# A four-layer macaron network in one kernel: GpSimd's set-up work is moved within four kinds of stages

### What is the reference?

```
x = x + 0.5 * L0_ffn(layernorm(x));  x = x + L0_attn(layernorm(x));  x = x + 0.5 * L0_ffn(layernorm(x))
x = x + 0.5 * L1_ffn(layernorm(x));  x = x + L1_attn(layernorm(x));  x = x + 0.5 * L1_ffn(layernorm(x))
... the same with L2 and L3
```

### What was edited?

GpSimd's set-up work stays the same in kind, and is placed otherwise:

- pick is built in the block of the constants, behind the unit matrix and the causal mask (and a drain), and no more in the block of the first norm.
- In the experts the clearing of tok waits until the first group of the turned norm is copied.
- In the linear attention the filling of val waits for all normalised tiles of VectorE. The two additions over 16 tiles become eight over four tiles: the first, ob to group 0, waits for the last square; then in each of the first four turns of the tile loop beta is added to one group of k.x, and ob to the next group of k.xn. The spreading of the first two tiles comes before them. VectorE no longer waits for the addition ahead of its first mask but, ahead of each read_output, for the group of its tile.
- In the gated attention the clearing of cols waits for the normalised tiles; the low part of wv comes next; ident16 and mask16 are made behind it.

```diff
-def constants(k, x_dram, load=None):
+def constants(k, x_dram, load=None, build=None):
...
+            if build is not None:
+                nc.gpsimd.drain()
+                build()
... in ProductKeys
-            @block.gpsimd
-            def _(pool):
-
-                pool.wait_ge(n_.affine.sem, n_.affine.at(1))
+            def build():
                 for at in range(0, P, PK_K):
                     rows = slice(at, at + PK_K)
                     own = k.ident[rows, rows].unsqueeze(1 + (at // PK_K + 1) % 2).to_broadcast([PK_K, PK_K, PK_K])
                     nc.gpsimd.tensor_tensor(self.pick[rows, :, :], own, own, ALU.mult)
... in experts_ffn, GpSimd
+            pool.wait_ge(copied.sem, copied.at(1))
             nc.gpsimd.memset(tok[:], 0.0).then_inc(cleared.sem, 1)
... in favor_attention, GpSimd
+            def add_row(to, row, g):
+                xs = to[:, g * GT:(g + 1) * GT, :]
+                return nc.gpsimd.tensor_tensor(xs, xs, row[:].unsqueeze(1).to_broadcast([P, GT, P]), ALU.add)
...
-            nc.gpsimd.memset(val[:], 0.0)
             nc.gpsimd.drain()
             for h in range(G):
                 nc.gpsimd.memset(own[part(h), h:h + 1], 1.0)
                 nc.gpsimd.drain()
+
+            pool.wait_ge(n_.xn_ready.sem, n_.xn_ready.at(NT - NG))
+            nc.gpsimd.memset(val[:], 0.0)
+            nc.gpsimd.drain()
             nc.gpsimd.memset(val[:, :, :, D:D + 1], 1.0).then_inc(set_up.sem, 1)
...
-            nc.gpsimd.tensor_tensor(k.xn[:], k.xn[:], ob[:].unsqueeze(1).to_broadcast([P, NT, P]), ALU.add).then_inc(biased.sem, 1)
-            nc.gpsimd.tensor_tensor(k.x[:], k.x[:], beta[:].unsqueeze(1).to_broadcast([P, NT, P]), ALU.add)
-            nc.gpsimd.drain()
             for n in range(SLOTS - 1):
                 spread_values(n)
+            pool.wait_ge(squared.sem, squared.at(2 * NG))
+            add_row(k.xn, ob, 0).then_inc(biased.sem, 1)
             for n in range(NT):
+                if n < NG:
+                    add_row(k.x, beta, n)
+                    if n + 1 < NG:
+                        add_row(k.xn, ob, n + 1).then_inc(biased.sem, 1)
                 if n + SLOTS - 1 < NT:
                     spread_values(n + SLOTS - 1)
... in favor_attention, VectorE
             def read_output(n):
+                dve.wait_ge(biased.sem, biased.at(n // GT + 1))
                 dve.wait_ge(out.sem, out.at(n + 1))
...
-            dve.wait_ge(biased.sem, biased.at(1))
             mask(0)
... in decay_heads, GpSimd
-            nc.gpsimd.tensor_copy(ident16[:], k.ident[:])
+            pool.wait_ge(n_.xn_ready.sem, n_.xn_ready.at(NT - NG))
             nc.gpsimd.memset(cols[:], 0.0)
             nc.gpsimd.drain()
+            pool.wait_ge(wv_high_ready.sem, wv_high_ready.at(1))
+            nc.gpsimd.tensor_tensor(wv_low[:], wv[:], wv_high[:].bitcast(FP32), ALU.subtract).then_inc(wv_low_ready.sem, 1)
+
+            nc.gpsimd.tensor_copy(ident16[:], k.ident[:])
             nc.gpsimd.affine_select(mask16[:].rearrange("p (g n) -> p g n", g=GT), ...).then_inc(tables.sem, 1)
-            pool.wait_ge(wv_high_ready.sem, wv_high_ready.at(1))
-            nc.gpsimd.tensor_tensor(wv_low[:], wv[:], wv_high[:].bitcast(FP32), ALU.subtract).then_inc(wv_low_ready.sem, 1)
```

More of the change, by code:

```diff
@@ L357, in load @@
                 sp.dma_start(self.up[:], up.rearrange("(c p) d -> p c d", p=P)).then_inc(loaded.sem, 16)
-            constants(k, x_dram, load)
+            def build():
+                for at in range(0, P, PK_K):
+                    rows = slice(at, at + PK_K)
+                    own = k.ident[rows, rows].unsqueeze(1 + (at // PK_K + 1) % 2).to_broadcast([PK_K, PK_K, PK_K])
+                    nc.gpsimd.tensor_tensor(self.pick[rows, :, :], own, own, ALU.mult)
+            constants(k, x_dram, load, build)
             block = inner.enter_context(nc.Block())
@@ L1887, in favor_attention @@
     set_up.passed(1)
-    biased.passed(1)
+    biased.passed(NG)
     for sig in (var_ready, std_ready, rstd_ready):
```

### What does the profiler show before the change?

How to read it: one execution, slowest core, us unless ns; L and a number is a source line. 1 busy time by engine, 2 the same in 40 slices (tenths; PEclk the granted TensorE clock), 3 DMA queues, 4 the chain that set the end, 5 groups by cost and what they waited for, 6 DMA issues and landing times. The chain is left out here.

```text
span 2198.4 us, 35931 instructions
## 1 busy us (share of the span) xinstructions
PE 1845.2 (84%) x11912; PEld 1450.3 (66%) x11943; DVE 1670.5 (76%) x4281; ACT 1171.9 (53%) x2203; POOL 1066.4 (49%) x922
## 2 busy tenths in 40 slices
PE   4888877968888889978997997996996589999856
PEld 3666664746666667756776885765884467777734
DVE  6989975779998787766777776676777956777787
ACT  3777754337777665534555653334554156666432
POOL 4899861228999656542654763400664321111022
PEclk9999999989999989987997998998998789999977
DMA  4000000000000024405442542002541010000000
GB/s 125 1 1 1 1 4 9 3 1 1 1 1 1 1 76 128 119 13 126 132 118 50 146 128 64 1 0 35 137 126 34 0 50 1 2 1 1 1 1 20
DMA packets 57474, 91.47 MB, mean 42 GB/s; under 512 B 8696, under 2 KB 19768, under 8 KB 57168
## 3 DMA queue, kind: packets, MB, share of 16 engines
q1 hardware_dynamic: 57296, 89.25, 14.7%
HBM read 87.34 MB, written 1.88 MB: 41 GB/s over the span
## 5 line engine op out<-in xcount | busy, mean ns | idle before, releaser
L1047 POOL TENSOR_TENSOR unit_hid_low<-unit_hid,unit_hid_high 128x512 fp32r<-128x512 f32 x272 | 353.1, 1299 | 273.4 <-ACT unit_hid_high L1223 273.2
L806 DVE SCALAR_TENSOR_TENSOR pk_chosen<-bank,pk_least,pk_sums 128x1024 f32<-128x1024 f32 x256 | 325.1, 1272 | 44.9 <-issue 36.0
L670 ACT COPY pk_sums<-bank 128x1024 f32<-128x1024 f32 x256 | 261.0, 1021 | 124.2 <-PE bank L568 123.9
L568 PE MATMUL bank<-pk_pick,pk_sim_both 128*128 128x512 f32 x512 | 191.0, 455 | 105.9 <-DVE pk_chosen L806 105.8
L484 POOL TENSOR_TENSOR pk_chosen<-pk_chosen 128x1024 f32<-128x1024 f32 (+1 forms) x126 | 265.7, 2112 | 13.9 <-DVE pk_chosen L806 13.9
L1104 PE MATMUL bank<-unit_x_high,units_high 128*128 128x512 f32 x544 | 222.5, 409 | 17.1 <-ACT unit_gact L1216 6.7
L1105 PE MATMUL bank<-unit_x_low,units_high 128*128 128x512 f32 x544 | 218.3, 401 | 0.0
L1106 PE MATMUL bank<-unit_x_high,units_low 128*128 128x512 f32 x544 | 217.8, 400 | 0.0
L1223 ACT CAST unit_hid_high<-unit_hid 128x512 fp32r<-128x512 f32 x272 | 166.8, 613 | 60.0 <-DVE unit_hid L1374 31.7
L568 PEld LDWEIGHTS bank<-pk_pick,pk_sim_both 128*128 128x128 f32 x512 | 78.9, 193 | 164.4 <-DVE pk_chosen L806 127.8
L1216 ACT ACTIVATE unit_gact<-bank,units_small 128x512 f32<-128x512 f32 x136 | 93.7, 689 | 104.2 <-PE bank L1106 102.9
(11 more groups left out here) (419 smaller groups left out, 4478.9 us busy)
## 6 DMA issues: line engine op xcount, KB each, us to landing
unit_comb<-comb_dram SPq DMA_DIRECT2D x136, 256.0 KB, 3.3
unit_comb<-comb_dram SPq DMA_DIRECT2D x272, 128.0 KB, 3.1
raw<-in_geglu_units SPq DMA_DIRECT2D x3, 774.0 KB, 6.3
raw<-in_swiglu_units SPq DMA_DIRECT2D x3, 768.0 KB, 9.3
dh_w<-in_de_w SPq DMA_DIRECT2D x1, 1024.0 KB, 6.1
out_x<-x_res SPq DMA_DIRECT2D x1, 1024.0 KB, 5.1
raw<-in_geglu_units SPq DMA_DIRECT2D x1, 967.5 KB, 9.9
raw<-in_swiglu_units SPq DMA_DIRECT2D x1, 960.0 KB, 12.0
```

The lines of the kernel that those rows point to most:

```text
L568: ins = nc.tensor.matmul(sums_ps[:, 2 * b + e, :], both[:, i % 2, h, :], pk.pick[:, e * PK_K // 2:(e + 1) * PK_K // 2, :].rearrange("p i j ...
L670: nc.scalar.copy(sums_sb[:, b, :].rearrange("p (e n) -> p e n", e=2), sums_ps[:, 2 * b:2 * b + 2, :]).then_inc(sums_out.sem, 1)
L806: nc.vector.scalar_tensor_tensor(chosen[:, h, :].rearrange("p (e n) -> p e n", e=2), sums_ps[:, 2 * b:2 * b + 2, :], least2[:, i % 2, h:h ...
L1047: nc.gpsimd.tensor_tensor(hid_low[:, i % HB, :], hid[:, i % HB, :], hid_high[:, i % HB, :].bitcast(FP32), ALU.subtract).then_inc(hidden.se ...
```

### How fast was the old version?

| | us |
|---|---|
| runs, median of 3 | 2201.78 (2200.39 to 2205.2) |
| profiled execution | 2200.24 |
| its span in the trace | 2198.4 |

### Did it help?

New time over old: 0.994, so faster.

The median is 2189.3 us (2189.16 to 2192.41, five runs) against 2204.54 for the kernel before in the same comparison (2200.39 to 2205.2): a ratio of 0.994, 95% interval 0.9925 to 0.9954, so 0.5 to 0.75% faster, or 13.2 us of 2205 with an interval from 10.1 to 16.5. The prediction was 2192.6 (2187.5 to 2197.5). The profiled execution took 2189.16 us; its span is 11.0 us shorter than that in the earlier trace rows, where 9.2 was forecast.

What follows compares the result with a forecast made beforehand. VectorE's normalising at block heads was taken to be held by GpSimd instructions. Gains 4.85 + 2.3 + 0.8 + 1.2 + 0.1 - 0.1, say 9.2, took the profiled 2200.24 to 2191.0; 1.54 for the median gave 2192.6 us (2187.5 to 2197.5).

Steps and rivals of the forecast that it cites:

- Picks, 4.85: First norm: without picks beside it, simw runs 4.85 us earlier, the norm hidden behind PE's folds up to a 10.7 start.
- Rival 2: Program head not hidden: VectorE starts past 10.7, all 4.85 us gone at a start of 15.6, giving 2197.4; chance 0.05.
- Memset of the experts' tokens, 0.77 x 3: Experts: additions of epsilon fall from 0.94 to 0.175 us in three of four calls, together 2.3 us gained.
- What was queued behind it, 0.4 x 2: Expert calls with new weights: 0.76 us gained, 0.35 lost by a held group 2 normalisation; net 0.4 each, 0.8 together.
- Memset of val, 1.2: Linear attention's head: addition of epsilon takes 0.175 instead of 1.44 us, gaining 1.2 us; bounds 0.5 and 1.3.
- Rows added in pieces, 0.1: Linear attention: squares no longer held by row additions, gain 0.1 us, far bound 1.38; pieces cost the token loop 0.
- rival 1: Linear attention: the row pieces hold VectorE among the tokens, 3.4 us come back, giving 2196.0; chance 0.10.
- The gated attention's tables, loss 0.1: Gated attention's head: pick_scores ends 1 us later, exponential hardly later; loss 0.1 us, bounds loss 1.1 and gain 0.13.
- The clock: TensorE's rises to 2.4 GHz aren't tied to the work: 2 us either way over five stages, nothing added to the sum.
- the stages gain at their heads and lose it at their ends: Sign that the forecast is wrong, in any stage: it would mean the clock or a transfer; no size given.
- The chance of faster: Whole kernel: chance 0.90 of being faster by more than 0.2%, that is below 2197.4 us.

Runs made afterwards that it cites:

- e8: Changed kernel with leave_low(0), in the two expert calls with new weights, waiting until group 2 is normalised; 2192.59 us, ratio 0.9931 to the kernel before.
- e2: Changed kernel with the picks put back beside the first norm; 2198.35 us, ratio 0.9956 to the kernel before.
- e6: Changed kernel with the four picks built twice; simw 6.96 us later, span of its one execution 2201.46 us.
- e9: Changed kernel with the gated attention's tables built as before; 2190.1 us, ratio 0.9926 to the kernel before.
- e12: Kernel before with only the linear attention's two row additions, still whole, put behind the eighth square; 2201.78 us, ratio 0.998 to the kernel before.
- e4: Kernel before with only the linear attention's part of the change; 2198.1 us, ratio 0.9967 to the kernel before.
- e5: Kernel before with only the gated attention's tables moved; 2207.51 us, ratio 1.001 to the kernel before.

### Why was the prediction right, point by point?

- **Picks, 4.85.** Right in size and reason: simw 4.94 us earlier, median -4.6 alone. The picks in 7.71 us, the start at 9.96, the limit at 10.85 where 10.7 was said. Rival 2 is excluded as the change stands, with 0.89 us of slack.
- **Memset of the experts' tokens, 0.77 x 3.** Right at the heads: epsilon in 0.175 us four times; PE's first project came 0.75 us earlier in the second call, which has no new weights, and 0.15 later in the fourth, where nothing was expected. By the length of whole stages the gain lay otherwise (0.2 and 1.0 us in these two), for which no cause is shown.
- **What was queued behind it, 0.4 x 2.** The held normalisation of group 2 came as said, at the place said, and cost nothing: the two calls gained 1.75 and 1.48 in all, so 0.98 and 0.71 beside the 0.77, not 0.4. The failed step is "so it loses about 0.35 us, and as PE is busy without a gap there": `e8` frees the instruction and moves PE by 0.02 to 0.04 us.
- **Memset of val, 1.2.** The first square came 1.08 us earlier (7.82 to 6.74) and the first mask 1.23. Right by the milestones of this pair; in `e2`, `e6`, `e8` and `e9`, with the same code in this stage, the square came at 7.2 to 7.3 and the mask at 45.1 to 45.2, so only half of it is left there.
- **Rows added in pieces, 0.1.** The step that failed, by its size: "that is the far bound. But they also need ScalarE's exponentials ... I take 0.1". Its rows were from an execution where beta's row had landed late. Against that execution 0.1 holds. Against the median it is 4.4 us (`e12`), and by the first mask over 5 in the other five profiles with before's code in this stage. The bound of 1.38 us was none: it took the place of the addition, set by a load's landing 0.8 us behind the first square's start, for fixed. The right bound asks what happens when that load lands an us sooner: the addition's whole 4.5 us in front of PE's first maps. The new wait and the pieces among the token tiles cost nothing, as said; rival 1 is refuted: in the whole token loop of the changed kernel the masks last 1.21 to 1.23 us and the additions of read_output 0.28 to 0.29, as before. The reason given, that one SBUF input is enough to be safe, is too wide: the normalising of the earlier trace rows has one such input and was held. The mask and read_output read PSUM.
- **The gated attention's tables, loss 0.1.** pick_scores and az came later as said, by 0.9 us (az at 15.01 to 15.21 in the profiles with the new order, 14.13 to 14.20 with the old). That the exponential doesn't feel az was right too: it starts 1.1 us or more behind it in every profile, and in `e4` it is late without a late az. What failed is the step "ScalarE's table load begins before az is there and ends at 1782.03": it took the load, the read of the values in front of it and PE's gates for fixed in time. They came 1.11 us later, at a granted clock of 0.63 where before had 0.75. If the new order brings that on, the term is the 1.2 us of the stage means and lies beyond the stated bound of 1.1; the ranges overlap (338.05 to 340.47 us with the old order, 337.36 to 341.01 with the new), so this stays open.
- **The clock.** 10.1 us less at 1.2 GHz between the two profiles, and 2.1 us of span more than the heads explain: about the 2 us either way. But one of the prediction's own signs of being wrong appeared, that "the stages gain at their heads and lose it at their ends": the second expert stage is 1.49 us longer than before, with its head 0.75 us shorter and 27.6 us at 1.2 GHz instead of 23.7. As to the sentence on runs that differ, two rises in one execution don't show it. The fourteen profiles do: the second product-key stage, with the same code in all, has 14.5 to 29.9 us at 1.2 GHz.
- **The total.** 2192.6 was 3.3 us above the median. That it came this near was partly luck, through two things that cancel. The sum started from 2201.78, the median of three runs, and the medians of later comparisons put the kernel before at 2204.5 to 2206.2, 3 to 4 us more. And the gain of 9.2 was too small: 13.2 was measured, with an interval that begins at 10.1, and the 4 us missing are about what the rows' term lacked. The chance of faster did not hang on either.

### What carries over to other kernels?

Before an instruction is priced from one profile, ask what starts it. If it is a load's landing, compare the landing with its neighbours' times: where a us sooner would put a long GpSimd instruction in front of a VectorE instruction that PE waits for, the price is that of the bad order, even if the profile at hand shows the good one. GpSimd's set-up belongs behind the instructions of VectorE that PE waits for at a block's head; there it made no difference whether it was two instructions or eight.

### What did the runs show of the hardware?

- The profiled execution of before took 2200.24 us. The 22, 13, 23 and 15 runs of that kernel in the four later comparisons lie at 2200.17 to 2211.16. A profile can be the best case of its kernel; so was that of `e5`, at 2200.49 us against a median of 2207.51.
- The same work can run at either clock. The heads of the linear attention in before and in `e12` agree to 0.02 us in the starts of VectorE's and ScalarE's instructions up to 5.49 us from the block's start, and then the same four products took 1.88 us in the one and 2.73 in the other. In the last tile of the first stage, behind the same idle time of 3.34 us, the same work ran at a granted clock of 0.57 before and 1.00 after:

```profile
312.00:316.00 4.00, 4.00 (x21) 3.73 (x19) 2.43 (x3) 2.02 (x2) 2.79 (x2) 0.57 0.02 4
```

```profile
307.00:311.00 4.00, 4.00 (x36) 3.92 (x35) 3.16 (x4) 2.63 (x3) 2.80 (x2) 1.00 0.02 4
```

  The first stage shrank by 6.79 us, where its head gave 4.94: 1.6 of the difference lie behind this place.
